# Moving statistics and one gate's products on TensorE, and summing channel halves there for the first and last chunks

**Profile.** How to read it: one execution, slowest core, us unless ns; L and a number is a source line. 1 busy time by engine, 2 the same in 40 slices (tenths; PEclk the granted TensorE clock), 3 DMA queues, 4 the chain that set the end, 5 groups by cost and what they waited for, 6 DMA issues and landing times.

```text
span 2280.1 us, 29909 instructions
## 1 busy us (share of the span) xinstructions
PE 2174.9 (95%) x9988; PEld 1800.4 (79%) x9988; DVE 1793.4 (79%) x2860; ACT 1186.7 (52%) x1979; POOL 1107.0 (49%) x1067
## 2 busy tenths in 40 slices
PE   6678999999999999999999999999999999999997
PEld 3367888888887888888888888888888888888887
DVE  7688887887878788787879878787987878797522
ACT  5645545555545555555555555555555555455444
POOL 3844454455545445554545455544545454453433
PEclk9779999999999999999999999999999999999999
DMA  9734444343444434344444444444444444434435
GB/s 311 237 102 133 138 133 128 107 133 102 143 115 124 133 107 132 110 135 118 130 125 115 124 118 126 124 124 124 115 133 117 124 118 124 124 111 121 134 116 144
DMA packets 479851, 298.41 MB, mean 131 GB/s; under 512 B 71120, under 2 KB 472656, under 8 KB 479696
## 3 DMA queue, kind: packets, MB, share of 16 engines
q1 hardware_dynamic: 474992, 284.59, 42.9%
q10 hardware_dynamic: 4704, 11.87, 1.5%
HBM read 273.07 MB, written 23.07 MB: 130 GB/s over the span
## 4 chain that ended last, share of the span: by engine, by line
PE 61%; DVE 17%; POOL 11%; issue 6%; ACT 5%; DMA 0%; SPq 0%; POOLq 0%; DVEq 0%; ACTq 0%
PE wide L1842 38%; PE bank L1842 23%; POOL H L747 3%; POOL G L747 3%; DVE e L1502 2%; DVE gt L1635 2%; DVE kk L1590 2%; DVE G L1639 2%; DVE mw L1499 1%; ACT L914 1%; DVE sw L1510 1%; POOL hs L734 1%; POOL hs L753 1%; POOL hs L739 1%; DVE e L1520 1%
## 5 line engine op out<-in xcount | busy, mean ns | idle before, releaser
L747 POOL TENSOR_TENSOR G<-gt,G 128x512 fp32r<-128x512 f32 (+1 forms) x272 | 385.4, 1419 | 423.5 <-ACT gt L1083 370.5
L1842 PE MATMUL wide<-G,ring 128*128 128x512 f32 (+1 forms) x2176 | 529.1, 392 | 8.3 <-DVE G L1639 8.1
L1842 PE MATMUL wide<-H,ring 128*128 128x512 f32 (+1 forms) x2176 | 522.1, 391 | 2.3 <-ACT H L1080 2.3
L1842 PEld LDWEIGHTS wide<-G,ring 128*128 128x128 f32 x2176 | 391.3, 189 | 88.3 <-DVE G L1639 15.1
L1842 PEld LDWEIGHTS wide<-H,ring 128*128 128x128 f32 x2176 | 395.6, 190 | 78.0 <-ACT H L1080 3.0
L747 POOL TENSOR_TENSOR H<-gt,H 128x512 fp32r<-128x512 f32 (+1 forms) x136 | 184.9, 1373 | 257.0 <-ACT gt L1083 257.0
L1842 PE MATMUL wide<-hx,ring 128*128 128x512 f32 (+1 forms) x1088 | 262.7, 394 | 2.5 <-DVE hx L1625 1.4
L1842 PE MATMUL bank<-kk,wcs 128*128 128x256 f32 x1024 | 242.0, 379 | 2.3 <-DVE kk L1593 2.2
L1842 PE MATMUL bank<-xn,wcs 128*128 128x256 f32 x1024 | 241.7, 379 | 0.4 <-DMA wcs<-w_cs 0.4
L1842 PEld LDWEIGHTS wide<-hx,ring 128*128 128x128 f32 x1088 | 197.8, 191 | 47.3 <-DVE hx L1625 1.8
L914 ACT ACT_TABLE_LOAD x170 | 218.1, 1283 | 3.0
(11 more groups left out here) (251 smaller groups left out, 3436.4 us busy)
## 6 DMA issues: line engine op xcount, KB each, us to landing
ring<-wlo SPq DMA_DIRECT2D x680, 256.0 KB, 3.2
wcs<-w_cs SPq DMA_DIRECT2D x256, 256.0 KB, 4.3
wlo<-st_hi SPq DMA_DIRECT2D x20, 512.0 KB, 6.5
cin<-c_in SPq DMA_DIRECT2D x64, 128.0 KB, 3.5
st<-h ACTq DMA_DIRECT2D x16, 512.0 KB, 5.8
out<-hres SPq DMA_DIRECT2D x32, 256.0 KB, 3.5
tpq<-tg SPq DMA_DIRECT2D x4, 896.0 KB, 5.9
pq<-tpq SPq DMA_DIRECT2D x62, 52.0 KB, 2.6
```

The costliest lines, as they stand in the source:

```text
L747: eng.tensor_tensor(split_to(u, i, 1), gt[:, i % 2, 0:width(u)], split_to(u, i, 0), ALU.subtract).then_inc(*c_pool.step(f"l{i}"))
L1842: return eng.matmul(out_, w, x, start=start, stop=stop, **kws)
```

**Old kernel.**

| | us |
|---|---|
| median of 3 runs | 2281.32 (2281.05 to 2282.55) |
| the profiled execution | 2281.82, span 2280.1 |
| TensorE busy | 2174.9 (95%) |
| VectorE busy | 1793.4 (79%) |
| ScalarE busy | 1186.7 (52%) |
| GpSimd busy | 1107.0 (49%) |
| TensorE busy in 0 to 400 us | 332.5 |
| TensorE busy in 1000 to 1600 us | 591.4 of 600 |

**Reference program.**

```python
x  = filter(x)                               # the tokens, "tok"
xn = layernorm(x) * g1 + b1                  # statistics of a: a_mean, a_var
k, v, r = split(xn @ W_tm)                   # kvr
x1 = x + sigmoid(r) * wkv(k, v)
xn2 = layernorm(x1) * g2 + b2                # statistics of b: b_mean, b_var
x2 = x1 + sigmoid(rr) * (square(relu(kk(xn2 @ W_cm))) @ W_cp)      # cm, cp
h  = layernorm(x + x2)                       # b_mean3, b_var3
f  = silu(h @ w1 * s1) * (h @ w2 * s2)       # w: eight tiles and eight gates
f  = gelu(f @ h1 * sh1)                      # k: eight tiles
f  = gelu(f @ h2 * sh2)                      # h: eight tiles
out = layernorm(h + f @ w3 * s3)             # y; statistics of d: d_mean, d_var
```

**Change tried.** Seven things are changed. (1) For chunks a below 4 and b below 3, and for the last two chunks d, TensorE takes the two channel halves as two products into the same sums, and GpSimd adds nothing. (2) In the first half of a unit the last of the eight blocks of k(0) and of k(1) comes behind the first seven of both. (3) The third mean comes after the first part of k(6), not before it. (4) The third variance of the unit's first chunk comes behind k(7)'s first part in the second half. (5) There the means of a and d come behind k(7)'s second part, and the variances of a and d each one part of h later. (6) In the opening VectorE centres the third norm ahead of a scan. (7) Two waits on GpSimd fall away or go to TensorE's own step.

```diff
+A_SUM, B_SUM, D_SUM = 4, 3, CH - 2
...
# GpSimd
-                if b is not None:
+                A = a is not None and a >= A_SUM
+                B = b is not None and b >= B_SUM
+                D = d is not None and d < D_SUM
+                if B:
                     b_sum(b, b % 2)
-                if a is not None:
+                if A:
                     a_sum(a, a % 2)
-                if d is not None:
+                if D:
                     d_sum(d, d % 2)
...
-                a_sum(0, 0)
-                a_sum_sq(0, 0)
...
-                b_sum(0, 0)
-                a_sum(1, 1)
-                b_sum_sq(0, 0)
-                a_sum_sq(1, 1)
...
-                b_sum3(0, 0)
-                b_sum_sq3(0, 0)
...
# ScalarE
             def b_sq(n, p):
                 after(eng, b_vec, "xc", n)
-                after(eng, b_pool, "sum_sq3", n - 1)
+                after(eng, b_pe, "var3", n - 1)
...
# VectorE
             def b_center3(n, p):
                 after(eng, b_pe, "mean3", n)
-                after(eng, b_pool, "sum3", n)
...
                 wkv_new(1, 1)
+                b_center3(0, 0)
                 wkv_aa(1, 1)
                 wkv_gap(1, 1)
-                b_center3(0, 0)
...
# TensorE
-            def mean(x, stat=S_ST):
-                return mm(bank[stat][:, 0:TOK], mean_w[:], x, True, True)
-
-            def var(x, stat=S_ST):
-                return mm(bank[stat][:, TOK:2 * TOK], mean_w[:], x, True, True)
+            def stat(at, k, *xs):
+
+                out_ = bank[at][:, k * TOK:(k + 1) * TOK]
+                for i, x in enumerate(xs):
+                    last = mm(win1(out_) if len(x.shape) == 3 else out_, mean_w[:], x, i == 0, i == len(xs) - 1)
+                return last
...
             def b_mean(n, p):
-                after(eng, b_pool, "sum", n)
+                if n >= B_SUM:
+                    after(eng, bs_pool, "sum", n - B_SUM)
+                    xs = [hsB]
+                else:
+                    after(eng, x_vec, "x1s", n)
+                    xs = halves(x1w[:, p])
                 if n == 0:
                     after(eng, a_vec, "nv", 0)
                 after(eng, a_vec, "r1", n)
-                mean(hsB).then_inc(*b_pe.step("mean"))
+                stat(S_ST, 0, *xs).then_inc(*b_pe.step("mean"))
...
                     w(4, 5, 6, 7)
                     if D:
                         d_var(d, dp)
-                    k(0, 0)
-                    k(1, 0)
+                    for blocks in (range(FT - 1), [FT - 1]):
+                        for m in range(2):
+                            if C:
+                                c_k(u, m, 0, lows, blocks)
                     k(0, 1)
                     k(1, 1)
                     kvr()
...
                     k(5, 0, 1)
+                    k(6, 0)
                     mean3()
-                    k(6, 0, 1)
-                    var3()
+                    k(6, 1)
                     tok()
                 else:
                     k(7, 0)
-                    means()
+                    if prev is not None:
+                        b_var3(prev, prev % 2)
+                    if B:
+                        b_mean(b, bp)
                     k(7, 1)
+                    if A:
+                        a_mean(a, ap)
+                    if D:
+                        d_mean(d, dp)
                     h(0, 0)
-                    variances()
+                    if B:
+                        b_var(b, bp)
                     h(1, 0)
+                    if A:
+                        a_var(a, ap)
+                    h(0, 1)
                     if D:
                         d_var(d, dp)
-                    h(0, 1)
                     h(1, 1)
```

More of the change, by code:

```diff
@@ L336, in build @@
         o_act = Line(sem("o_act"), ["x", "sq", "rstd", "sig"])
-        a_pool = Line(sem("a_pool"), ["sum", "sum_sq", "d2"])
+        as_pool = Line(sem("as_pool"), ["sum", "sum_sq"])
+        bs_pool = Line(sem("bs_pool"), ["sum", "sum_sq"])
+        hs_pool = Line(sem("hs_pool"), ["sum3", "sum_sq3"])
+        a_pool = Line(sem("a_pool"), ["d2"])
         a_pe = Line(sem("a_pe"), ["tok0", "tok1", "mean", "var", "kvr1", "kvr2", "kvr0"])
@@ L344, in build @@
         x_vec = Line(sem("x_vec"), ["y", "ry", "x1", "x1s"])
-        b_pool = Line(sem("b_pool"), ["sum", "sum_sq", "xx", "sum3", "sum_sq3"])
+        b_pool = Line(sem("b_pool"), ["xx"])
         b_pe = Line(sem("b_pe"), ["mean", "var", "cm0", "cm1", "cp0", "cm2", "cp1", "cm3", "cp2", "cp3",
@@ L699, in a_sum @@
                 eng.tensor_tensor(win1(hs1), cur(half(xw[:, p], 0)), cur(half(xw[:, p], 1)),
-                                  ALU.add).then_inc(*a_pool.step("sum"))
+                                  ALU.add).then_inc(*as_pool.step("sum"))
             def a_sum_sq(n, p):
@@ L704, in a_sum_sq @@
                 after(eng, a_pe, "mean", n)
-                eng.tensor_tensor(hs1, sq1[:, 0], sq1[:, 1], ALU.add).then_inc(*a_pool.step("sum_sq"))
+                eng.tensor_tensor(hs1, sq1[:, 0], sq1[:, 1], ALU.add).then_inc(*as_pool.step("sum_sq"))
             def a_d2(n, p):
@@ L717, in b_sum @@
                 eng.tensor_tensor(win1(hsB), cur(half(x1w[:, p], 0)), cur(half(x1w[:, p], 1)),
-                                  ALU.add).then_inc(*b_pool.step("sum"))
+                                  ALU.add).then_inc(*bs_pool.step("sum"))
             def b_sum_sq(n, p):
@@ L722, in b_sum_sq @@
                 after(eng, b_pe, "mean", n)
-                eng.tensor_tensor(hsB, sqB[:, 0], sqB[:, 1], ALU.add).then_inc(*b_pool.step("sum_sq"))
+                eng.tensor_tensor(hsB, sqB[:, 0], sqB[:, 1], ALU.add).then_inc(*bs_pool.step("sum_sq"))
             def b_xx(n, p):
@@ L733, in b_sum3 @@
                 after(eng, h_vec, "ny3", n - 1)
-                eng.tensor_tensor(hs3[:], x2[:, 0], x2[:, 1], ALU.add).then_inc(*b_pool.step("sum3"))
+                eng.tensor_tensor(hs3[:], x2[:, 0], x2[:, 1], ALU.add).then_inc(*hs_pool.step("sum3"))
             def b_sum_sq3(n, p):
@@ L738, in b_sum_sq3 @@
                 after(eng, b_pe, "mean3", n)
-                eng.tensor_tensor(hs3[:], sqB[:, 0], sqB[:, 1], ALU.add).then_inc(*b_pool.step("sum_sq3"))
+                eng.tensor_tensor(hs3[:], sqB[:, 0], sqB[:, 1], ALU.add).then_inc(*hs_pool.step("sum_sq3"))
             def c_low(u, i):
@@ L1893, in a_tok, with halves @@
                 last.then_inc(*a_pe.step(f"tok{t}"))
-            def mean(x, stat=S_ST):
-                return mm(bank[stat][:, 0:TOK], mean_w[:], x, True, True)
-            def var(x, stat=S_ST):
-                return mm(bank[stat][:, TOK:2 * TOK], mean_w[:], x, True, True)
-            def b_mean(n, p):
-                after(eng, b_pool, "sum", n)
+            def stat(at, k, *xs):
[3 more added lines that the diff above has]
+                return last
+            def halves(w):
+                return [cur(half(w, h)) for h in range(CT)]
+            def b_mean(n, p):
+                if n >= B_SUM:
[4 more added lines that the diff above has]
+                    xs = halves(x1w[:, p])
                 if n == 0:
@@ L1906, in b_mean @@
                 after(eng, a_vec, "r1", n)
-                mean(hsB).then_inc(*b_pe.step("mean"))
+                stat(S_ST, 0, *xs).then_inc(*b_pe.step("mean"))
             def b_var(n, p):
-                after(eng, b_pool, "sum_sq", n)
-                if isinstance(n, int) and n == 0:
+                if n >= B_SUM:
+                    after(eng, bs_pool, "sum_sq", n - B_SUM)
+                    xs = [hsB]
+                else:
+                    after(eng, b_act, "sq", n)
+                    xs = [sqB[:, 0], sqB[:, 1]]
+                if n == 0:
                     after(eng, a_vec, "xc", 1)
-                var(hsB).then_inc(*b_pe.step("var"))
+                stat(S_ST, 1, *xs).then_inc(*b_pe.step("var"))
             def a_mean(n, p):
-                after(eng, a_pool, "sum", n)
+                if n >= A_SUM:
+                    after(eng, as_pool, "sum", n - A_SUM)
+                    xs = [hs1]
+                else:
+                    after(eng, a_act, "x", n)
+                    xs = halves(xw[:, p])
                 if n == 1:
@@ L1920, in a_mean @@
                     after(eng, b_vec, "k7", n - 2)
-                mean(hs1, S_ST if n < 2 else S_G).then_inc(*a_pe.step("mean"))
+                stat(S_ST if n < 2 else S_G, 0, *xs).then_inc(*a_pe.step("mean"))
             def a_var(n, p):
-                after(eng, a_pool, "sum_sq", n)
+                if n >= A_SUM:
+                    after(eng, as_pool, "sum_sq", n - A_SUM)
+                    xs = [hs1]
+                else:
+                    after(eng, a_act, "sq", n)
+                    xs = [sq1[:, 0], sq1[:, 1]]
@@ L1925, in a_var @@
                 if n == 1:
                     after(eng, b_vec, "nv", 0)
-                var(hs1, S_ST if n < 2 else S_G).then_inc(*a_pe.step("var"))
```

(49 more changed lines are left out.)

**After the run.** Run time stayed within half a per cent, up by 0.24%.

The changed kernel takes 2287.67 us (median of 9 runs, 2285.54 to 2289.57), the kernel before 2281.32 us in the same comparison: a ratio of 1.0024, 95% interval 1.0014 to 1.0034. It is slower by about 6 us. The profiled execution has a span of 2285.9 us against 2280.1 us.

The account below looks back on a forecast made before the run. TensorE was taken to bound the kernel between 400 and 2140 us; minus 2 us over 14 units, nearly all won waits returning, and about 11 us saved at the ends gave 2268 us, between 2249 and 2282.

Parts of the forecast that it names:

- the new waits cost 3.0 us per unit against 3.1 for the old ones: Steady units of two chunks: removed TensorE waits return nearly whole as new ones, leaving minus 2 us over 14 units.
- four old waits: TensorE's waits of about 0.5 us per unit: three for GpSimd's sums of channel halves, one for the last gate's block.
- The last gate's block: First half of a unit: TensorE's wait of about 0.5 us for this block goes, with other products put ahead.
- The third mean: Moved behind k(6)'s first part, it delays ScalarE's squares and gelus, then GpSimd; the mean of b may wait 0.5 us.
- The means of a and d: Unit's second half, behind k(7)'s second part: gelu about 1 us later, h(0) 1.4 us earlier, a wait near 1.9 us.
- The refill: Time TensorE loses behind each wait, estimated at 0.3 us and counted for old and new waits alike.
- what stays is at the ends, about 11 us: Lasting gain: opening without GpSimd's queue, third statistic sooner, first two units some 5 us, last chunks some 2 us.
- The opening itself: Before the first units: direct products take out GpSimd's queue (1.5 us), and the third statistic comes 2 us sooner.
- The doubled products: At the ends, two products per statistic cost 0.4 us each, where TensorE is mostly idle.
- The first unit won more than forecast: Start of the run: the first two units were to gain some 5 us.
- The strongest case named for slower: The eighth gelu's wait reaches 3 us and the ends give only 5 us: 2290 us; slower had chance 0.09.

**Why the prediction was wrong.**

The prediction was 2268 us, 2249 to 2282, faster with 0.76; measured 2287.67 us, slower by 0.24%. It named two of the three new waits, with their causes, and left out the third, at kvr (the attention block's products behind the first layer norm); its sum for a unit was too small by about 0.8 us, and that turns the sign.

**The main cause of the measured outcome.** Taking the means of a and d behind k(7)'s second part put a chain through VectorE and ScalarE in front of the next products: ScalarE issues the eighth gelu only behind the squares of a, which need the mean of a, and h(0) reads that gelu. TensorE stands there for 1.56 us in every unit, 20.3 us between 400 and 2140 us. With TensorE's new order kept and the gelu alone put ahead of the squares on ScalarE, the kernel took 2269.15 us, 18.5 us less, and this wait was gone. With the means of a and d put back on TensorE alone it took 2270.85 us. Of the 0.72 us by which a unit grew, 0.50 lie in the stretch where these means were moved. The Trainium skill (TensorE: Matmul & The Clock Gate, Architectural detail: the array is 16× 32×32, not 1× 128×128, at the engine queue depths) says that ScalarE's and VectorE's queues are strictly first in, first out; the trace agrees, since the gelu, whose input was ready 3.3 us before, started at 1142.63, right behind the squares and copies. The prediction had this chain; what it had wrong is the next step.

**Step "the new waits cost 3.0 us per unit against 3.1 for the old ones", the step that failed.** The prediction took four old waits off, each with a refill that it estimated at 0.3 us (the time TensorE loses behind a wait), set two new ones against them, 1.9 us in h(0) and 0.5 at the mean of b, and came out nearly even: minus 2 us over 14 units, though 14 times minus 0.1 is minus 1.4. Measured were three new waits, 1.56, 0.88 and 0.65 us, and the 15 units lost 11.0 us. The two named ones were off by minus 0.34 and plus 0.38, which cancel; the third was put at nothing.

- The last gate's block. Its 0.54 us were counted as won. But VectorE works through the last gate and the norm of a in a row, and kvr needs that norm, which is finished 25.54 us behind w(0) before and after the change. Before, kvr started 0.1 us later; in the changed kernel kvr comes to stand for 0.65 us, and the way from w(0) to kvr takes 25.59 us against 25.64. The gain is 0.05 us, where the prediction had 0.54 and a refill of 0.3. This omission, 0.8 us per unit, is as large as the whole miss (minus 0.1 forecast, plus 0.72 measured in the same unit). It is read from the stretches; no run puts the last blocks back alone.
- The third mean. The new wait at the mean of b was put at 0.5 us and was 0.88; the way from kvr to the mean of b grew by 0.26 us. With the third mean and its variance put back alone the kernel took 2284.62 us, 3 us less, and this wait was gone. That holds beside the late means of a and d: with these put back alone the kernel was faster (2270.85 us) than with all three moves undone (2274.69 us).
- The means of a and d. The wait was put at 1.9 us and was 1.56; this term was rather too high. One cause: before the change the gelu ended some 0.7 us ahead of the block that reads it (gelu to 1137.77; h(0) from 1136.76, a block every 0.25 us), not 0.5 as the prediction read.
- The refill. No single row shows the 0.3 us. In sum the size fits: the changed kernel and the three runs with a move undone or ScalarE's order changed all have three waits a unit in place of four, and comparing the waits' totals with the unit's length leaves 0.15 to 0.4 us for the missing one (an estimate; 14.8 us more waits in 13 units, 1.14 each, lengthen a unit by 0.75).

**Step "what stays is at the ends, about 11 us".** The mechanism was right and the size too large. With the sums at the ends alone, and TensorE's order as before, the kernel took 2274.69 us: 5.3 us won up to unit 1 where 8.5 were forecast, and 2.7 us in the last unit where 2 were. The opening itself, forecast at 3.5 us, won nothing and lost 2.0: the first product of w(0) came at 157.36 in the changed kernel and 155.37 before. Its input was finished only 0.4 us later (155.74 against 155.31); the other 1.6 us TensorE stood with its input ready, for no cause that the profile names (the last section has more). The doubled products were put at 0.4 us each. In the timeline of the changed kernel's opening:

```profile
103.39 2.08 PE L1842 MATMUL bank<-x1w,mean_w 128*128 128x256 f32 x4 [8.19 <-DVE x1w L1561]
106.34 2.04 PE L1842 MATMUL bank<-xw,mean_w 128*128 128x256 f32 x4 [0.87 <-DVE xn L1570]
109.25 2.05 PE L1842 MATMUL bank<-kk,mean_w 128*128 128x256 f32 x4 [0.87 <-DVE xn L1475]
113.55 2.05 PE L1842 MATMUL bank<-e,mean_w 128*128 128x256 f32 x4 [2.25 <-DVE kk L1464]
```

Each statistic takes 2.04 to 2.08 us, where the single product took 1.19 to 1.22 us before, so the second one costs 0.85 us and not 0.4; they follow one another through VectorE and ScalarE. The 2.05 us won at the first (103.39 against 105.44) are lost by the fourth (113.55 against 113.46), and the third mean, forecast 2 us sooner, started 1.2 us later (145.73 against 144.53). The granted clock goes with this, in the table by stretch (start and end, length, busy time of TensorE, its weight loads, VectorE, ScalarE and GpSimd, clock, DMA share, GB/s):

```profile
95.00:119.00 24.00, 11.81 (x23) 6.71 (x22) 14.64 (x22) 14.72 (x27) 22.82 (x50) 0.59 0.75 225
```

The granted clock is 0.59 (0.64 before). Of TensorE's two levels, 1.2 and 2.4 GHz, it had the lower one for the most part here, behind the idle time of 8.19 us; a single such product takes 0.59 us in a steady unit, as at 1139.15. The first unit won more than forecast: with the ends alone, from its w(0) to that of unit 1 it took 107.3 us (157.76 to 265.02) against 115.0, 7.7 us where 5 were forecast.

**The strongest case named for slower** (the gelu's wait at 3 us, the ends giving only 5 us, 2290 us) had the ends right, at 5.2 us with the moves in place, and the time near, but not the way: the wait was 1.56 us, and the wait at kvr, which it did not weigh, made the difference.

**What to carry to other kernels.**

A wait of TensorE for another engine's sum is not won by putting other products ahead of it unless what that sum feeds can also come later: follow it through the next engine's queue to the next product that reads it, and see what else stands behind it in that queue. Before a wait is counted as won, look at the wait right behind it on the same chain, as at kvr here. When a statistic is moved on one engine, move with it whatever an in-order neighbour issues behind it: here one gelu ahead of one chunk's squares and four copies was worth 18.5 us, as much as TensorE's waits for GpSimd's sums had been between 400 and 2140 us (17.4). And judge moves together: a move that costs time beside another can pay without it.

**What the runs showed of the hardware.**

Two things were not expected. In the changed kernel the first product behind the branch on the low weights (w(0) of the first unit) stands for 2.73 us with no releaser in the profile ("issue"), 1.6 us after its input was finished (155.74 to 157.36); the four other kernels with the same opening show 2.8 to 3.0 us, while the kernel before shows 1.0 us there, ended by VectorE. The Trainium skill (Runtime: NRT & Kernel Launch, Instruction fetch mechanics) says that instructions are fetched ahead in sequence, in blocks, and that a taken branch to a block that is not loaded waits for its fetch. That would fit, but the kernel before has the branch too, without such a stand, and no run here tests it.

GpSimd's add of two 128x256 halves takes 0.72 to 0.75 us in places and up to 1.19 us in others. In the rows read here the slow ones lie beside VectorE's operations on two tensors: at 1135.55 the add took 1.18 us, and VectorE's product beside it (e<-pq, from 1134.47) 1.67 us, where the median of its 58 is 0.68 us. The Trainium skill (GPSIMD Engine Reference, Specifications) says that GpSimd shares its interfaces to SBUF, the on-chip memory, with VectorE, with contention when VectorE's instruction has two inputs there; the rows agree, and no run here isolates it.
